# Four layer norms on one Trainium2 core: inverse deviations from ScalarE and VectorE instead of GpSimd, and the middle norm by pairs of tiles

### What is the reference?

```python
def layernorm(x, eps=1e-5):
    m, v = mean(x, -1), var(x, -1)
    return (x - m) / sqrt(v + eps)

z  = layernorm(x)                       # norm 0, x is 512 x 128 on each core
xn = layernorm(z) * ln_w + ln_b         # folded into norm 0: factor 1 + eps, eps * eps
a  = sigmoid(log_gamma) * tanh(xn @ Wa.T + Wa_b)
u  = xn @ WB.T + WB_b
a_hat = fft(a);  a_hat *= sigmoid(2 * (1 - abs(a_hat)))
h  = real(ifft(scan(a_hat, fft(u))))    # h[t] = a_hat[t] * h[t-1] + u_hat[t], over the 512 rows
y  = h @ WC.T + WC_b + D_skip * z
x1 = x + layernorm(y)                   # norm 1
z1 = layernorm(x1)                      # norm 2
t  = z1 * rsqrt(mean(z1 * z1, -1) + eps) * norm_scale
logits = t @ gate_w + gate_b            # 8 experts, the best 2 weighted by softmax
y2 = sum over the experts of w[e] * (swiglu(t @ w1[e] + b1[e]) @ w2[e] + b2[e])
out = x1 + layernorm(z1 + y2)           # norm 3
```

### Which lines change?

All four norms get their inverse deviation from a square root on ScalarE and a reciprocal on VectorE. ScalarE loads the square root's table at the start, and changes tables once more after norm 0 (to the sigmoid's), in the middle and after the last expert's first layer. ScalarE's share in the last tile of norms 0 and 2 goes to VectorE. VectorE's order in norms 1 and 2 is by pairs: pair 0 is normalised before pair 1's second statistics. On TensorE all of expert 0 goes by pairs, the transposes of pair 1 standing behind expert 0's products of pair 0. At the end, tiles 2 and 3 are centred by VectorE instead of ScalarE.

```diff
-            def rstd(k, i):
-                pool.wait_ge(var_done[k], i + 1)
-                pool.tensor_tensor(rs[:, k, 1, tiles(i)], var[:, k, 1, tiles(i)], half[:, 0:PT],
-                                   ALU.pow).then_inc(rs_done[k], 1)
...
+            def deviation(k, t):
+                factor, add = (1.0 + EPS, eps[:, 0:1]) if k in (0, 2) else (1.0, eps[:, 1:2])
+                act.wait_ge(mv_done[k], t.stop)
+                act.activation(std[:, k, t], mv[:, k, t, 1], ACT.Sqrt, bias=add, scale=factor).then_inc(std_done[k], 1)
             act.wait_ge(two_set, 1)
-            act.activation(warm[:], two[:], ACT.Sigmoid)
-            centre_last(0, Z, X, 1)
+            act.activation(warm[:, 0:1], two[:], ACT.Sqrt)
+            act.wait_ge(eps_set, 2)
+            for i in range(PAIRS):
+                deviation(0, tiles(i))
+            act.activation(warm[:, 1:2], two[:], ACT.Sigmoid)
             act.wait_ge(first_in, 16)
             act.activation(gam[:], log_gamma, ACT.Sigmoid).then_inc(gam_done, 1)
-            scale_last(0, Z, z_last_done)
...
-            act.activation(warm[:], two[:], ACT.Silu)
-            for e in range(BEFORE_H, EARLY):
-                keep_w1_rest(e)
-            centre_last(2, Z1, X1u, 2)
-            scale_last(2, Z1, z1_last_done)
-            for i in range(PAIRS):
+            act.activation(warm[:, 3:4], two[:], ACT.Sqrt)
+            def round_t(i):
                 act.wait_ge(z1T_done, i + 1)
                 act.activation(tT_hi[:, pair_cols(i)], bank[:, Z1T + i, 0:PT * P], ACT.Identity,
                                scale=norm_scale).then_inc(thi_done, 1)
+            deviation(1, tiles(0))
+            deviation(1, tiles(1))
+            deviation(2, tiles(0))
+            for e in range(BEFORE_H, EARLY):
+                keep_w1_rest(e)
+            round_t(0)
+            deviation(2, tiles(1))
+            act.activation(warm[:, 4:5], two[:], ACT.Silu)
+            round_t(1)
...
+            act.activation(warm[:, 5:6], two[:], ACT.Sqrt)
             for n, t in enumerate(ENDS):
-                act.wait_ge(plain_done[3], n + 1)
-                for j in range(t.start, t.stop):
-                    act.activation(On[:, j, :], acc[:, j, :], ACT.Identity,
-                                   bias=nmean[:, 2, j:j + 1]).then_inc(centred, 1)
+                deviation(3, t)
+                if n == 0:
+                    act.wait_ge(nmean_done, 1)
+                    for j in range(t.start, t.stop):
+                        act.activation(On[:, j, :], acc[:, j, :], ACT.Identity,
+                                       bias=nmean[:, j:j + 1]).then_inc(centred, 1)
...
+            def invert(k, n, t):
+                dve.wait_ge(std_done[k], n + 1)
+                dve.reciprocal(rs[:, k, 1, t], std[:, k, t]).then_inc(rs_done[k], 1)
+                dve.wait_ge(rs_done[k], n + 1)
...
+            marks = [read(1, j, y_tile(j)) for j in pair(0)]
+            for j in pair(0):
+                gather(1, j, marks[j])
+            marks += [read(1, j, y_tile(j)) for j in pair(1)]
+            invert(1, 0, tiles(0))
+            for j in pair(0):
+                first_sum(j)
+            for j in pair(1):
+                gather(1, j, marks[j])
+            marks = [read(2, j, x1u_tile(j)) for j in pair(0)]
+            for j in pair(0):
+                gather(2, j, marks[j])
+            invert(1, 1, tiles(1))
+            for j in pair(1):
+                first_sum(j)
+            second_norm(0)
+            marks += [read(2, j, x1u_tile(j)) for j in pair(1)]
+            for j in pair(1):
+                gather(2, j, marks[j])
+            low_part(0)
+            second_norm(1)
+            for i in range(PAIRS):
+                plain(2, i)
+            low_part(1)
...
             def finish(k):
                 t = ENDS[k]
-                dve.wait_ge(rs_done[3], k + 1)
+                if k > 0:
+                    dve.wait_ge(mv_done[3], t.stop)
+                    link(dve.tensor_scalar(On[:, t, :], acc[:, t, :], mv[:, 3, t.start, 0:1], None, ALU.subtract))
+                invert(3, k, t)
...
             sum_stats(ENDS[1], meanwhile=lambda: add(2 * first_half - PT))
             add(2 * first_half - 1)
+            finish(1)
             sum_stats(ENDS[2])
-            finish(1)
             finish(2)
...
-            for i in range(PAIRS):
-                pe.wait_ge(z1_done, min(PT * (i + 1), TT - 1))
-                if i == PAIRS - 1:
-                    pe.wait_ge(z1_last_done, 1)
-                turn(i, Z1, z1T_done, bank[:, Z1T + i, :])
...
+            def begin(i):
                 pe.wait_ge(thi_done, i + 1)
-                for h in range(HB):
-                    mlp1_high(0, 0, h, pair_cols(i))
+                for k in range(2):
+                    for h in range(HB):
+                        mlp1_high(0, k, h, pair_cols(i))
                 pe.wait_ge(tlo_done, i + 1)
-                for h in range(HB):
-                    mlp1_low(0, 0, h, pair_cols(i))
-            pe.wait_ge(w1_split, EARLY)
-            for h in range(HB):
-                mlp1_half(0, 1, h)
+                for k in range(2):
+                    for h in range(HB):
+                        mlp1_low(0, k, h, pair_cols(i))
+            pe.wait_ge(z1_done, PT)
+            turn(0, Z1, z1T_done, bank[:, Z1T, :])
+            pe.wait_ge(w1_split, EARLY)
+            begin(0)
+            pe.wait_ge(z1_done, TT)
+            turn(1, Z1, z1T_done, bank[:, Z1T + 1, :])
+            begin(1)
```

More of the change, by code:

```diff
@@ L105, in build @@
         two = sb("two", [P, 1])
-        warm = sb("warm", [P, 1])
+        warm = sb("warm", [P, 6])
         idle = sb("idle", [P, 512], BF16)
@@ L123, in build @@
         rs = sb("rs", [P, 4, 2, TT])
-        nmean = sb("nmean", [P, 3, TT])
+        std = sb("std", [P, 4, TT])
+        eps = sb("eps", [P, 2])
+        nmean = sb("nmean", [P, TT])
         nb = sb("nb", [P, TT])
@@ L184, in build @@
         b1l_done = sem("b1l_done")
-        var_done = [sem(f"var_done{k}") for k in range(4)]
+        mv_done = [sem(f"mv_done{k}") for k in range(4)]
+        std_done = [sem(f"std_done{k}") for k in range(4)]
+        eps_set = sem("eps_set")
         plain_done = [sem(f"plain_done{k}") for k in range(4)]
@@ L189, in build @@
         nmean_done = sem("nmean_done")
-        centred_last = sem("centred_last")
         z_done = sem("z_done")
-        z_last_done = sem("z_last_done")
         zT_done = sem("zT_done")
@@ L213, in build @@
         z1_done = sem("z1_done")
-        z1_last_done = sem("z1_last_done")
         z1T_done = sem("z1T_done")
@@ L335, in rstd_first @@
                 pool.tensor_tensor(rs[:, k, 0, :], var[:, k, 0, :], half[:], ALU.pow).then_inc(rs_plain[k], 1)
-            for i in range(PAIRS):
-                rstd(0, i)
             pool.wait_ge(gam_done, 1)
@@ L345, in _ @@
             pool.tensor_scalar(b1g[:], b1[:, :, 0, :], ALPHA, None, ALU.mult).then_inc(b1l_done, 1)
-            for i in range(PAIRS):
-                rstd(1, i)
-            for i in range(PAIRS):
-                rstd(2, i)
             pool.wait_ge(rs_done[1], PAIRS)
@@ L358, in _ @@
             rstd_first(2)
[L361 to L364, removed]
         @block.scalar
         def _(act):
[L368 to L378, removed]
-            act.wait_ge(two_set, 1)
-            act.activation(warm[:], two[:], ACT.Sigmoid)
-            centre_last(0, Z, X, 1)
+            def deviation(k, t):
+                factor, add = (1.0 + EPS, eps[:, 0:1]) if k in (0, 2) else (1.0, eps[:, 1:2])
+                act.wait_ge(mv_done[k], t.stop)
+                act.activation(std[:, k, t], mv[:, k, t, 1], ACT.Sqrt, bias=add, scale=factor).then_inc(std_done[k], 1)
+            act.wait_ge(two_set, 1)
+            act.activation(warm[:, 0:1], two[:], ACT.Sqrt)
[3 more added lines that the diff above has]
+            act.activation(warm[:, 1:2], two[:], ACT.Sigmoid)
             act.wait_ge(first_in, 16)
             act.activation(gam[:], log_gamma, ACT.Sigmoid).then_inc(gam_done, 1)
-            scale_last(0, Z, z_last_done)
             act.wait_ge(zT_done, 1)
@@ L399, in _ @@
             act.wait_ge(two_set, 1)
-            act.activation(warm[:], two[:], ACT.Sqrt)
+            act.activation(warm[:, 2:3], two[:], ACT.Sqrt)
             act.wait_ge(mag2_done, 1)
@@ L491, in link, with read, gather @@
                 settle()
[L493 to L505, removed]
+            def read(k, j, source):
+                return loose(dve.bn_stats(st[:, k, j, :], source))
+            def gather(k, j, upto):
+                settle(upto)
+                dve.bn_aggr(mv[:, k, j, :], st[:, k, j, :]).then_inc(mv_done[k], 1)
+            def invert(k, n, t):
+                dve.wait_ge(std_done[k], n + 1)
+                dve.reciprocal(rs[:, k, 1, t], std[:, k, t]).then_inc(rs_done[k], 1)
+                dve.wait_ge(rs_done[k], n + 1)
             def plain(k, i):
```

(56 more changed lines are left out.)

### What does the profiler show before the change?

The page is one execution under the profiler, slowest core; times in us unless marked ns, Lnnn a source line. Parts: engine busy times, 40 slices in busy tenths (PEclk is TensorE's granted clock), DMA queues, the critical chain, the costliest instruction groups (busy, mean ns, idle before and its releaser), DMA issues.

```text
span 76.4 us, 1231 instructions; the slowest of 8 cores (75.2 to 76.4 us)
## 1 busy us (share of the span) xinstructions
PE 67.9 (89%) x392; PEld 48.9 (64%) x394; DVE 59.6 (78%) x229; ACT 42.7 (56%) x74; POOL 11.9 (16%) x25
## 2 busy tenths in 40 slices
PE   3997899998974999899999999999999999999600
PEld 1332664764410824498888877888889999999500
DVE  2457398999989599590999999953998998899960
ACT  6107789809499003689699999489995000030130
POOL 3039800000000074400560000000000000030150
PEclk9999999999999659999999999999999999999999
DMA  0779899980000000000000000000000000000202
GB/s 4 158 161 200 161 360 275 422 336 22 9 0 0 0 0 0 0 0 4 0 0 0 0 0 9 0 0 0 4 0 0 0 0 9 0 0 1 67 0 69
DMA packets 2278, 4.34 MB, mean 57 GB/s; under 512 B 216, under 2 KB 1504, under 8 KB 2144
## 3 DMA queue, kind: packets, MB, share of 16 engines
q1 hardware_dynamic: 2272, 4.26, 19.2%
HBM read 4.00 MB, written 0.26 MB: 56 GB/s over the span
## 4 chain that ended last, share of the span: by engine, by line
PE 61%; DVE 19%; ACT 5%; DMA 5%; issue 3%; POOL 2%; POOLq 1%; SPq 1%; ACTq 0%
PE bank L980 18%; PE bank L956 10%; PE bank L957 10%; PE bank L961 10%; DMA X<-in_x 5%; PE bank L848 4%; PE bank L905 3%; PE bank L915 2%; ACT L404 2%; PE bank L1030 1%; DVE q L608 1%; PE bank L868 1%; DVE q L610 1%; POOL rs L329 1%; PE bank L1014 1%
## 5 line engine op out<-in xcount | busy, mean ns | idle before, releaser
L848 PE MATMUL bank<-idle 128*128 128x512 bf16 x46 | 13.2, 430 | 1.7 <-DVE idle L523 1.2
L980 PEld LDWEIGHTS bank<-w_s,hid 128*128 128x128 f32 x128 | 14.4, 192 | 0.1
L980 PE MATMUL bank<-w_s,hid 128*128 128x128 f32 x128 | 14.5, 275 | 0.0
L956 PE MATMUL bank<-tT_hi,w_hi 128*128 128x512 f32 (+1 forms) x34 | 13.2, 392 | 0.2 <-ACT tT_hi L441 0.2
L957 PE MATMUL bank<-tT_hi,w_lo 128*128 128x512 f32 (+1 forms) x34 | 12.9, 381 | 0.0
L961 PE MATMUL bank<-tT_lo,w_hi 128*128 128x512 f32 (+1 forms) x34 | 12.6, 381 | 0.0
L458 ACT ACTIVATE glu<-bank,b1g 128x512 f32<-128x512 f32 x16 | 10.9, 689 | 2.3 <-PE bank L961 2.2
L452 ACT ACTIVATE lin<-bank,b1l 128x512 f32<-128x512 f32 x16 | 10.9, 689 | 0.1
L848 PEld LDWEIGHTS bank<-idle 128*128 128x128 bf16 x48 | 4.8, 109 | 9.7 <-issue 3.4
L770 DVE SCALAR_TENSOR_TENSOR acc<-bank,wts,acc 128x128 f32<-128x128 f32 x32 | 9.9, 345 | 1.1
L755 DVE SCALAR_TENSOR_TENSOR hid<-glu,lin 128x1024 f32<-128x1024 f32 (+1 forms) x9 | 9.9, 1105 | 0.8
(11 more groups left out here) (137 smaller groups left out, 87.9 us busy)
## 6 DMA issues: line engine op xcount, KB each, us to landing
w_s<-in_w SPq DMA_DIRECT2D x4, 512.0 KB, 9.4
w_s<-in_w SPq DMA_DIRECT2D x1, 1024.0 KB, 12.1
third_s<-in_third SPq DMA_DIRECT2D x1, 348.0 KB, 5.2
X<-in_x SPq DMA_DIRECT2D x2, 128.0 KB, 2.9
second_s<-in_second SPq DMA_DIRECT2D x1, 128.0 KB, 4.3
out<-fin SPq DMA_DIRECT2D x1, 128.0 KB, 1.9
out<-fin SPq DMA_DIRECT2D x2, 64.0 KB, 1.6
first_s<-in_first SPq DMA_DIRECT2D x1, 99.0 KB, 3.7
```

The lines of the kernel that those rows point to most:

```text
L848: pe.matmul(bank[:, to, :], idle[:, 0:P], idle[:], start=True, stop=True)
L956: pe.matmul(dst, w1_hi[:, e, c], tT_hi[:, t], start=True, stop=False)
L980: return pe.matmul(to, hid[:, e, h, j * P:(j + 1) * P], w2_s[:, e, h * D:(h + 1) * D], start=(h == 0), stop=(h == HB - 1))
```

### How fast was the old version?

| what | value |
|---|---|
| time, median of 3 | 78.55 us (78.49 to 78.80) |
| the profiled execution's own time | 78.21 us |
| its span on the slowest core | 76.4 us (core 6; the others 75.2 to 76.2) |
| TensorE busy | 67.9 us, 89% |
| VectorE busy | 59.6 us, 78% |
| ScalarE busy | 42.7 us, 56% |
| GpSimd busy | 11.9 us, 16% |
| chain of waits, by engine | TensorE 61%, VectorE 19%, ScalarE 5%, GpSimd 2% |
| GpSimd power, 128x2 (norms 0 to 2), six | 0.74 us each |
| GpSimd power in norm 3, three | 0.63 us each |
| VectorE reciprocal, 128x4 (routing) | 0.18 us |
| ScalarE function table load | 1.28 us |

### Did it help?

The edit cost 0.59% of the run time.

The changed kernel takes 79.12 us (median of 5, 78.96 to 80.54), the kernel before 78.55 us on the same chip: a ratio of 1.0059, 95% interval 1.0034 to 1.0084, so about 0.5 us slower. Ratios here leave out executions in which one die lags or which lie over 1.5% above the fastest of their kernel; of the changed kernel's five these are the two at 80.40 and 80.54 us, which count in its median.

What follows compares the result with a forecast made beforehand. TensorE runs without pause from expert 0's first product to its second layers' end, so the chain through VectorE and ScalarE before it and norm 3's tail count: 78.55 + 0.25 + 0.6, end zero, gives 79.4 us, range 78.6 to 80.2.

Steps and rivals of the forecast that it cites:

- 0.25 (start): Ahead of the projections: the sigmoid's table load of 1.28 us moves ScalarE's first transposed pair from 6.95 to about 7.25; 0.25 us later.
- 0.6 (middle): Norms 1 and 2 and expert 0: first transposes 0.45 us forward, but a newly exposed gap of 1.04 us; net 0.6 us later.
- 0 (end): Norm 3's tail: the 0.65 us power goes; square root, reciprocal, VectorE centring and later tile 3 statistics replace it; zero within 0.1 us.
- a gap of 1.04 us: Expert 0, pair 1: TensorE idles 0.44 us from transpose to high part, then 0.60 us to the first product; hidden before.
- a gain of 0.45 us: Pair 0's first transposes come some 0.45 us earlier, as pair 1's second statistics (0.48 us) and aggregates move behind pair 0's norm.
- The prediction's way to the other side: Strongest counter-case: pair 0 forward by 0.8 us, most start delay hidden, tail gives 0.3 us; ends at 78.3 us.
- the hidden start: Part of the counter-case: most of the delay at the start (0.25 us) does not show in the total.
- the gain of 0.3 us at the end: Part of the counter-case: norm 3's tail gives 0.3 us instead of zero within 0.1 us.
- the aside that it costs more where the idle products still run: Middle: more than the net 0.6 us is lost on a core where idle products still run when pair 0 is ready; no size given.

### Why the prediction's total held and its middle did not

The kernel became about 0.5 us slower (79.12 us against 78.55 us, ratio 1.0059, 1.0034 to 1.0084), where 79.4 us had been forecast as 78.55 + 0.25 (start) + 0.6 (middle) + 0 (end). The direction is right, but the main term of the sum was wrong: between two cores at the full clock the middle differs by 0.01 us. That the total lay near is partly luck, as 0.27 us from two stretches that had been put at nothing, or not named, stand in for part of the 0.6 us.

**Start, forecast +0.25 us by ScalarE's change of tables: held.** From VectorE's begin on the second pair of x to the tanh it takes 3.94 us instead of 3.72 us, +0.22 us. ScalarE reads the first transposed pair 0.36 us later, behind the load of the sigmoid's table. With the start alone put back it took 3.71 to 3.82 us on six cores; on the other two ScalarE had to wait for transposes that stood behind TensorE's first idle products.

**Middle, forecast +0.6 us (a gap of 1.04 us less a gain of 0.45 us): wrong at the full clock, where it is zero.** The gap between expert 0's products of pair 0 and of pair 1, in which TensorE waits while pair 1's transposes go through ScalarE, was sized well: it measured 0.95 us from the transposes to the next product. With 0.09 us for the narrower products of expert 0's second half it makes 1.04 us more from the first product to the logits, so that the very number is chance. A kernel with pair 1's transposes moved ahead of the low products took back 0.3 us of it. The term that failed is how much earlier pair 0 comes. Forecast was 0.45 us; measured against the state products, the last of the scan, its transposes come 0.86 us and its first product 1.06 us earlier. I had counted only pair 1's second statistics moving behind pair 0's norm (0.42 us: from the first sums of norm 1, x plus the normalised y, to the norm 2.15 us instead of 2.57 us). I had missed that norm 1 gains too: the first sums start 1.31 us after the first statistics and no longer 1.79 us (0.48 us), as they wait for no power on GpSimd and stand ahead of pair 1's aggregates. The remaining 0.16 us lies between the norm and the first product: ScalarE writes the high part 0.42 us after the transposes and no longer 0.64 us, as it has no last tile to scale in front of it. With the whole middle put back, the way from the state products to the logits was the same, 9.90 against 9.89 us (9.95 us in the new order with the same added tile). The prediction's way to the other side named a gain of 0.8 us for pair 0, and that came true; the hidden start and the gain of 0.3 us at the end that it also needed did not. By its own terms that way adds up to about 78.5 us (78.55 + 1.04 - 0.8 - 0.3, with the start hidden), not to 78.3 us.

**Middle, the aside that it costs more where the idle products still run: the only cost of the middle that showed.** Thirteen idle products, which keep TensorE's clock up, stand ahead of the transposes. When the granted clock falls to 0.50 (1.2 GHz) at the state products, TensorE reaches the transposes 1.63 us later. The old order lost 0.57 us by that (logits 10.47 us instead of 9.90 us after the first state product), since TensorE waited there 0.68 us for the norm of pair 0 and 0.44 us for that of the last tile anyway; the new one loses 1.6 us (11.57 us instead of 9.95 us, in the kernels with an added tile of 64 bytes), as its pair 0 is ready just when the idle products end. With six idle products instead of thirteen such a core reached the transposes 5.17 us after the first state product and not 6.54 us; but in 9 of 13 executions the kernel then took 82.0 to 83.2 us, and the traced one of them shows a core that lost the full clock later, at the first expert. The Trainium skill ("TensorE: Matmul & The Clock Gate", Part 1) has the same two levels, 1.2 and 2.4 GHz; the trace agrees, with 0.50 and 1.00. The metric is the slowest of 8 cores, so one core suffices. With an unused tile added, so that a core at the full clock ran at 0.12 us from before, six of ten executions had a core at 76.9 us or more and took 78.73 to 79.34 us, the other four 78.19 to 78.28 us: a ratio of 1.0059 (1.0020 to 1.0098). Eight of the nine late cores had a mean clock of 0.972 to 0.975, about that of the traced cores with the low clock ahead of the transposes (0.973 to 0.978). With the middle put back (and a tile of the same size) the kernel took 78.22 us, a ratio of 0.9959 (0.9913 to 1.0005), and none of four executions exceeded 78.32 us, though the traced one had a core with the low clock.

**First layers, not in the forecast: +0.09 us.** The change adds and shrinks small tiles, which moves the larger ones. Twelve passes, the products of one expert's first layer, take 2.80 us instead of 2.79 us. A tile of 64 bytes that nothing uses took 0.44 us off this stretch, so where the tiles lie can make far more than this difference; that it makes just the 0.09 us is likely and not shown.

**End, forecast zero within 0.1 us: +0.18 us.** The last tile's own way got shorter, 1.13 us instead of 1.47 us, and the last addition came 0.16 us earlier. But tile 2's finish now stands ahead of tile 3's statistics and moves them back by 0.68 us (1.05 us instead of 0.37 us behind the last addition). The forecast had named this order among what replaces GpSimd's power and put the whole at nothing; it was mis-sized by 0.18 us. With the old tail put back it was 2.53 us from TensorE's end to the last result on all cores, against 2.71 us.

**The main cause of the measured 0.5 us.** Two cores at the full clock, compared, differ by 0.50 us: start 0.22, tail 0.18, first layers 0.09, scan 0.02, middle -0.01. Start and tail are the change's own fixed cost: the load of the sigmoid's table on ScalarE ahead of the projections, and tile 2's finish ahead of tile 3's statistics. Taking GpSimd out of the norms and pairing them has bought a middle that is no shorter. On top lies a cost that only some executions have, 1.1 us more than before on a core with the low clock ahead of the transposes. It was shown on the variants. It is not in the measured ratio: in the three executions behind it the slowest core had 77.3, 77.2 and 77.3 us at mean clocks of 0.997, 0.993 and 0.993, while every traced core with the low clock there had 0.978 or less, and in the traced one the slowest core was one whose rows came late. The other two executions, of 80.40 and 80.54 us, were not traced, and what made them long stays open.

### What carries over to other kernels?

Idle work that keeps the clock up is a wait like any other: moving a consumer forward until it stands right behind it makes the idle work part of the critical path, at the lowest clock that it may meet, and on the slowest of 8 cores. Here that was 1.6 us on such a core instead of 0.57 us. When a pipeline is split by pairs, count the whole round trip (TensorE, ScalarE, TensorE) of the second pair, here 0.95 us, as a gap, unless independent products are put behind its transposes. When parts of a change are put back one at a time, keep the placement of the tiles or run a control for it: here an unused tile was worth 0.44 us, more than the start (0.22 us) or the tail (0.18 us).

### What did the runs show of the hardware?

- A tile of 64 bytes per partition, unused, changed the passes over 512 columns from 0.233 to 0.227 us at the full granted clock (2.80 to 2.72 us for twelve), and the stretch from the logits to TensorE's end from 36.66 to 36.22 us. Why it matters wasn't tried.
- The granted clock was at 0.50 for some 3 us from the state products on in some cores of an execution and not in others with the same program. Over the eight traced executions, 31 cores had TensorE waiting 1.16 or 1.17 us ahead of those products, and 11 of them had the low clock ahead of the transposes; 31 had it waiting 0.47 to 0.56 us, and none of them had it. On all these 31 the clock had been at 0.50 earlier, in the scan, at some time between 14 and 22 us.
- With six idle products, TensorE waited 1.29 us ahead of the transposes on core 1 and kept the full clock; core 2 waited 1.79 us and had 0.50 from 32 us to about 42 us. Its span was 80.5 us, that of core 1 76.0 us.
